# A two-layer interaction network on one core: six product slots, ten products in three passes, and split and plain granules in turn

### Which function is being tuned?

```python
# ids (2048, 39), 39 tables with rows of 16; e: (2048, 39, 16)
e = jnp.stack([tbl_0[ids[:, 0]], ..., tbl_38[ids[:, 38]]], axis=1)

def _cin_layer(h, h0, W, b):
    z = jnp.einsum('bhd,bmd->bhmd', h, h0)
    z = z.reshape(z.shape[0], -1, z.shape[-1])
    y = jnp.einsum('oc,bcd->bod', W, z) + b[None, :, None]
    return jax.nn.relu(y)

y0 = _cin_layer(e, e, W0, b0)                  # W0 (128, 39*39)
next_hidden, direct0 = (y0[:, :64, :], y0[:, 64:, :])
direct1 = _cin_layer(next_hidden, e, W1, b1)   # W1 (128, 64*39)
z = jnp.sum(jnp.concatenate([direct0, direct1], axis=1), axis=-1)
h = jnp.concatenate([z, dense_ctx], axis=1)    # (2048, 208)
h = jnp.maximum(h @ W_top1 + b_top1, 0.0)      # 512
h = jnp.maximum(h @ W_top2 + b_top2, 0.0)      # 256
y = h @ W_top3
```

### Which lines change?

The ring has six slots. Layer 1 has eight units instead of seven (four of three blocks, four of two); four of them, 10 blocks in all, are split and 10 are plain. Layer 0's one-block unit is formed for both banks by one instruction. In each step VectorE forms the two split granules and then, in each bank in turn, the plain granule and the low of the split one; TensorE runs plain and split granules in turn. The high and low rings have nine banks, handed out by a table, instead of three slots of three. The sums of direct0 of a tile (64x128 on each half of the partitions) are moved by ScalarE and joined by VectorE in that tile, where before one move and one join of 64x2048 came in the last tile.

```diff
-UNITS1 = [[(0, 0), (1, 0), (2, 0)], [(0, 1), (1, 1), (2, 1)], [(0, 2), (1, 2), (2, 2)], [(0, 3), (1, 3), (2, 3)],
-          [(3, 0), (3, 1), (3, 2)], [(4, 0), (4, 1), (4, 2)], [(3, 3), (4, 3)]]
-SPLIT_AT0, SPLIT_AT1 = (), (1, 3, 5)
+UNITS1 = [[(0, j), (1, j), (2, j)] for j in range(RY)] + [[(3, j), (4, j)] for j in range(RY)]
+SPLIT_AT0, SPLIT_AT1 = (), (0, 2, 4, 6)
 MOST = 3
-S_FREE = ((1, 0, 2), NBANK * 4), ((4, 3), NBANK * 7)
+S_FREE = ((1, 0, 2), NBANK * 4), ((4, 3), NBANK * 8)
...
+def parts(unit):
+    return (tuple(range(NBANK)),) if len(unit) * NBANK <= MOST else tuple((q,) for q in range(NBANK))
+
+def granules(steps):
+    return [(unit, banks, split) for first, second in steps for unit, split in ((first, True), (second, False))
+            if unit is not None for banks in parts(unit)]
...
-NUNIT, NSPLIT = 5, 3
+NUNIT = 6
+SPLIT_BANKS = 9
+SPLIT_AT = (0, 3, 6, 0, 3, 5, 7, 3)
...
+def shares_banks(order):
+    unit = [unit for _, unit in split_granules(STEPS1)]
+    held = [set(range(at, at + len(one))) for at, one in zip(SPLIT_AT, unit)]
+    return max((n for n in range(order) if held[n] & held[order]), default=None)
...
# TensorE, a step of a layer
                     else:
-                        plains(False)
-                        split_passes(end)
+                        for n, m in zip(of_plain, of_split):
+                            plain_part(n, False)
+                            split_part(m, end)
...
# ScalarE, the highs
-                    if not isinstance(done.splits, int) or done.splits + order >= NSPLIT:
-                        act.wait_ge(splits_used, done.splits + (order + 1 - NSPLIT))
+                    if not isinstance(free, int) or free > 0:
+                        act.wait_ge(splits_used, free)
...
+            def move_sums0(i):
+                act.wait_ge(sums0, i + 1)
+                nc.scalar.activation(feat_b[H1:P, bass.ds(i * P, P)], direct0_sums[0:H1, :],
+                                     ACT.Copy).then_inc(sums0_moved, 1)
...
# VectorE, a step of a layer
                 for step, (split_unit, plain_unit) in enumerate(steps):
                     whole = []
-                    if split_unit is not None:
-                        arrived(split_unit)
-                        for q in range(NBANK):
-                            slot_free()
...
-                    arrived(plain_unit)
-                    for q in range(NBANK):
-                        slot_free()
-                        form(unit_ring[0:rows, (turn.units + formed) % NUNIT], plain_unit, q, left, right)
-                        formed += 1
+                    for granule in granules([(split_unit, plain_unit)]):
+                        unit, _, is_split = granule
+                        arrived(unit)
+                        slot_free()
+                        slot = unit_ring[0:rows, (turn.units + formed) % NUNIT]
+                        form(slot, granule, left, right)
+                        formed += 1
+                        recent.append(is_split)
+                        if is_split:
+                            splits += 1
+                            whole.append(slot[:, 0:len(unit), :])
+                            continue
                         plains += 1
...
+                        if whole:
+                            at = slice(SPLIT_AT[lows], SPLIT_AT[lows] + len(split_unit))
+                            dve.wait_ge(highs_formed, done.splits + (lows + 1))
+                            nc.vector.tensor_tensor(low_ring[0:rows, at, :], whole.pop(0),
+                                                    high_ring[0:rows, at, :].bitcast(F32),
                                                     ALU.subtract).then_inc(lows_formed, 1)
+                            lows += 1
...
-            def join_sums0():
-                dve.wait_ge(sums0_moved, 1)
-                nc.vector.tensor_tensor(feat_b[H1:P, :], feat_b[H1:P, :], direct0_sums[H1:P, :],
-                                        ALU.add).then_inc(feat_b_ready, 1)
+            def join_sums0(i):
+                dve.wait_ge(sums0_moved, i + 1)
+                own = feat_b[H1:P, bass.ds(i * P, P)]
+                nc.vector.tensor_tensor(own, own, direct0_sums[H1:P, :], ALU.add).then_inc(sums0_joined, 1)
...
-                layer1(i, L1_ODD, 1)
+                layer1(i, L1_ODD, 1, joins_of(i))
...
-            layer1(i, L1_LAST, 1, ((), (), (join_sums0,)), previous=STEPS1)
+            layer1(i, L1_LAST, 1, joins_of(i), previous=STEPS1)
```

More of the change, by code:

```diff
@@ L85 @@
 STEPS0, STEPS1 = steps_of(UNITS0, SPLIT_AT0), steps_of(UNITS1, SPLIT_AT1)
+def parts(unit):
[3 more added lines that the diff above has]
+            if unit is not None for banks in parts(unit)]
 REDUCE_AT = 1
 AHEAD = NBANK
-NUNIT, NSPLIT = 5, 3
+NUNIT = 6
+SPLIT_BANKS = 9
+SPLIT_AT = (0, 3, 6, 0, 3, 5, 7, 3)
+WT1_USED, FEAT_USED = 4, 1
 HID1, HID2 = 512, 256
@@ L103, in size @@
 def size(steps):
-    splits = sum(split is not None for split, _ in steps)
-    return Count(*(NBANK * n for n in (len(steps) + splits, len(steps), splits)))
+    formed = granules(steps)
+    splits = sum(split for _, _, split in formed)
+    return Count(len(formed), len(formed) - splits, splits)
 def kinds(steps):
-    return [split for first, _ in steps for split in ((False,) if first is None else (True, False))
-            for _ in range(NBANK)]
+    return [split for _, _, split in granules(steps)]
 def plus(*counts):
@@ L119, in split_granules @@
 def split_granules(steps):
[L121 to L126, removed]
+    return [(n + 1, unit) for n, (unit, _, split) in enumerate(granules(steps)) if split]
+def shares_banks(order):
+    unit = [unit for _, unit in split_granules(STEPS1)]
+    held = [set(range(at, at + len(one))) for at, one in zip(SPLIT_AT, unit)]
+    return max((n for n in range(order) if held[n] & held[order]), default=None)
 C0, C1 = size(STEPS0), size(STEPS1)
@@ L135 @@
 PER_TILE = plus(C0, C0, C1, C1)
-assert PER_TILE.units % NUNIT == 0 and PER_TILE.splits % NSPLIT == 0
+assert PER_TILE.units % NUNIT == 0 and C0.splits == 0 and C1.splits == len(SPLIT_AT)
 ALL = plus(*[PER_TILE] * TILES)
@@ L183, in interaction_kernel @@
         unit_ring = sb("unit_ring", [P, NUNIT, MOST, BANK])
-        high_ring = sb("high_ring", [P, NSPLIT, MOST, BANK], F32R)
-        low_ring = sb("low_ring", [P, NSPLIT, MOST, BANK], F32R)
+        high_ring = sb("high_ring", [P, SPLIT_BANKS, BANK], F32R)
+        low_ring = sb("low_ring", [P, SPLIT_BANKS, BANK], F32R)
         hidden = sb("hidden", [H1, COLS])
@@ L198, in interaction_kernel @@
         feat_b = sb("feat_b", [P, B])
-        direct0_sums = sb("direct0_sums", [P, B])
+        direct0_sums = sb("direct0_sums", [P, P])
         wt3_sb = sb("wt3_sb", [P, M2])
@@ L202, in interaction_kernel @@
         bt2_sb = sb("bt2_sb", [P, M2])
-        units_flat, highs_flat, lows_flat = (ring[:].rearrange("p g n c -> p (g n c)")
-                                             for ring in (unit_ring, high_ring, low_ring))
+        units_flat = unit_ring[:].rearrange("p g n c -> p (g n c)")
+        highs_flat, lows_flat = (ring[:].rearrange("p n c -> p (n c)") for ring in (high_ring, low_ring))
         w0_plain_in = units_flat[0:P0, 0:2 * len(PLAIN0) * OUT].rearrange("p (o n c) -> p o n c", o=2, c=OUT)
@@ L214, in interaction_kernel @@
         h2_sb = units_flat[:, M1 * BANK:(M1 + 2 * M2) * BANK].rearrange("p (b m c) -> p b m c", b=2, c=BANK)
-        assert ALL.splits % NSPLIT == 0
-        WT1, FEAT = MOST * BANK, MOST * BANK + 2 * BANK
+        H1_AT, FEAT_AT = 2 * BANK, (2 + M1) * BANK
+        assert 2 * HID1 <= H1_AT and FEAT_AT + 2 * BANK <= SPLIT_BANKS * BANK
         wt1_high, wt1_low = (flat[:, 0:2 * HID1].rearrange("p (a c) -> p a c", c=HID1)
                              for flat in (highs_flat, lows_flat))
-        feat_high, feat_low = (flat[:, WT1:FEAT].rearrange("p (a c) -> p a c", c=BANK)
+        feat_high, feat_low = (flat[:, FEAT_AT:FEAT_AT + 2 * BANK].rearrange("p (a c) -> p a c", c=BANK)
                                for flat in (highs_flat, lows_flat))
-        h1_high, h1_low = (flat[:, FEAT:FEAT + M1 * BANK].rearrange("p (m c) -> p m c", c=BANK)
+        h1_high, h1_low = (flat[:, H1_AT:FEAT_AT].rearrange("p (m c) -> p m c", c=BANK)
                            for flat in (highs_flat, lows_flat))
@@ L263, in interaction_kernel @@
         sums0_moved = sem("sums0_moved")
-        feat_b_ready = sem("feat_b_ready")
+        sums0_joined = sem("sums0_joined")
         head_weights_in = sem("head_weights_in")
@@ L426, in transpose_x, with plain, split @@
                 last.then_inc(x_transposed, 1)
-            def plain(acc, unit, q, weights, order, slot, rows, first, last):
+            def plain(acc, granule, weights, order, slot, rows, first, last):
+                unit, banks, _ = granule
                 for n, pair in enumerate(unit):
```

(115 more changed lines are left out.)

11 lines of the change are left out of this document (removed).

### What did one profiled run look like?

One profiled execution on the slowest core, in us unless ns is written; L12 is line 12 of the kernel. 1 busy time (PEld: TensorE's weight loads), 2 busy tenths in 40 slices (PEclk: granted clock), 3 DMA queues, 4 the chain that ended last, 5 costly groups with the idle time before them and its releaser, 6 DMA issues.

```text
span 1573.6 us, 14269 instructions
## 1 busy us (share of the span) xinstructions
PE 1460.9 (93%) x4320; PEld 806.7 (51%) x4320; DVE 1375.9 (87%) x898; ACT 498.2 (32%) x373; POOL 945.7 (60%) x643
## 2 busy tenths in 40 slices
PE   0189999999999999999999999999999999999999
PEld 0035555555555555555555555555555545555565
DVE  1168999999999999999999999999999999999972
ACT  0022333333232333233332333232323333333354
POOL 7788888888888586785858587685858500000000
PEclk9999999999999999999999999999999999999999
DMA  2579778766676777766766777667767766664500
GB/s 66 116 173 218 185 192 188 183 171 168 162 182 168 188 191 178 178 170 163 178 172 167 182 192 179 171 161 179 179 167 175 191 176 178 163 156 122 139 0 1
DMA packets 105992, 254.53 MB, mean 162 GB/s; under 512 B 19166, under 2 KB 47694, under 8 KB 105955
## 3 DMA queue, kind: packets, MB, share of 16 engines
q1 hardware_dynamic: 85524, 248.83, 60.9%
q0 software_dynamic: 20448, 5.45, 4.3%
HBM read 236.50 MB, written 17.70 MB: 162 GB/s over the span
## 4 chain that ended last, share of the span: by engine, by line
PE 66%; DVE 20%; issue 7%; POOL 2%; DMA 2%; ACT 0%; DVEq 0%; SPq 0%; ACTq 0%; POOLq 0%
PE ps L430 47%; PE ps L439 16%; DVE unit_ring L747 12%; DVE low_ring L792 8%; POOL emb L401 2%; DMA x_tiles<-x_rows 1%; PE ps_x L424 1%; PE ps L533 1%; DMA y_rows<-hidden 1%; PE ps L534 0%; PE ps L571 0%; PE ps L535 0%; PE ps_x L534 0%; PE ps_x L533 0%; PE ps_x L535 0%
## 5 line engine op out<-in xcount | busy, mean ns | idle before, releaser
L430 PE MATMUL ps<-unit_ring,w_sb 128*128 128x512 f32 (+1 forms) x2304 | 1014.6, 597 | 52.8 <-DVE unit_ring L747 50.6
L401 POOL DMA_INDIRECT emb<-in_tbl,ids_ring x624 | 936.6, 1501 | 203.9 <-issue 189.8
L747 DVE TENSOR_TENSOR unit_ring<-s_tiles,t_tiles 128x1536 f32<-128x1536 f32 (+1 forms) x448 | 730.0, 1678 | 73.2 <-PE ps L430 72.8
L430 PEld LDWEIGHTS ps<-unit_ring,w_sb 128*128 128x128 f32 (+1 forms) x2304 | 435.3, 191 | 580.2 <-issue 489.2
L611 ACT ACTIVATE high_ring<-unit_ring 128x1536 fp32r<-128x1536 f32 x192 | 285.6, 1488 | 716.4 <-DVE unit_ring L747 680.8
L792 DVE TENSOR_TENSOR low_ring<-unit_ring,high_ring 128x1536 fp32r<-128x1536 f32 x192 | 328.5, 1753 | 0.0
L747 DVE TENSOR_TENSOR unit_ring<-x_tiles 117x1536 f32<-117x1536 f32 (+1 forms) x192 | 255.8, 1401 | 74.2 <-DMA x_tiles<-x_rows 56.9
L439 PE MATMUL ps<-high_ring,w_high 128*128 128x512 f32 x576 | 264.1, 458 | 1.4 <-DVE low_ring L792 1.4
L439 PE MATMUL ps<-low_ring,w_high 128*128 128x512 f32 x576 | 225.5, 392 | 0.0
L439 PE MATMUL ps<-high_ring,w_low 128*128 128x512 f32 x576 | 224.6, 390 | 0.0
L641 ACT ACTIVATE direct<-ps,b_sb 128x1024 f32<-128x1024 f32 x32 | 66.2, 2069 | 241.9 <-PE ps L439 240.1
(11 more groups left out here) (39 smaller groups left out, 199.2 us busy)
## 6 DMA issues: line engine op xcount, KB each, us to landing
s_tiles<-x_rows SPq DMA_DIRECT2D x160, 512.0 KB, 10.2
x_tiles<-x_rows SPq DMA_DIRECT2D x160, 468.0 KB
t_tiles<-y_rows SPq DMA_DIRECT2D x128, 512.0 KB, 8.0
emb<-in_tbl,ids_ring POOLq DMA_INDIRECT x624
x_rows<-x_stage SPq DMA_DIRECT2D x32, 256.0 KB, 2.4
y_rows<-hidden SPq DMA_DIRECT2D x32, 256.0 KB, 6.0
x_tiles<-in_wt SPq DMA_DIRECT2D x2, 512.0 KB, 7.9
x_rows<-x_stage SPq DMA_DIRECT2D x16, 56.0 KB, 2.0
```

Of the source, the lines that this page charges most:

```text
L401: nc.gpsimd.indirect_dma_start(out=emb[i % EMBS][:, f * D:(f + 1) * D], out_offset=None, in_=tables[f], in_offset=bass.IndirectOffsetOnAxi ...
L430: mm = nc.tensor.matmul(acc[:, q * BANK:(q + 1) * BANK], weights[:, order.index(pair), :], unit_ring[0:rows, slot, n, :], start=(first and ...
L747: nc.vector.tensor_tensor(out[:, 0:len(unit), :], operand(left, [a for a, _ in unit]), operand(right, [b for _, b in unit]), ALU.mult).the ...
```

### How long did it take before?

| | |
|---|---|
| time, median of 3 (range) | 1578.34 us (1576.01 to 1580.6) |
| the profiled execution's own time | 1575.69 us |
| its span | 1573.6 us |
| PE busy | 1460.9 us (93%) |
| DVE busy | 1375.9 us (87%) |
| ACT busy | 498.2 us (32%) |
| POOL busy | 945.7 us (60%) |
| forming products (L747), DVE idle before it, ended by PE | 72.8 us (layer 1) |
| plain matmuls (L430), PE idle before them, ended by DVE | 50.6 us |
| chain that ended last | PE 66%, DVE 20%, issue 7% |
| granted TensorE clock | 0.998 |

### What was predicted before the run?

The prediction took TensorE to bound the kernel before, VectorE close behind. A half falling from 44.7 to 44.0 us gives 0.7 x 31 = 21 us, plus about 1 us for the join: 1556 us, range 1544 to 1576.

### Faster or slower?

The kernel now needs 2.2% less time.

The kernel after takes 1543.38 us, median of 4 (1540.53 to 1546.07), beside 1577.86 us (1576.01 to 1580.6) for the kernel before on the same chip: a ratio of 0.978, 95% interval 0.9766 to 0.9794, that is 34.5 us less. The profiled execution of the kernel after is the slowest of its four (1546.07 us, span 1544.1 us), that of the kernel before one of its faster ones, so the two traces have 29.5 us between them, and the rest is the spread of the executions.

The account below looks back on a forecast made before the run.

Parts of the forecast that it names:

- the prices: Costs per bank on TensorE: plain block 0.86 us, split 0.69; VectorE granules of three, two, one blocks: 1.67, 1.14, 0.61.
- What bounds the kernel before: Main loop before: TensorE bounds, 43.6 us of work in a 44.7 us half; VectorE close behind, 41.9 us.
- The work after: Each half after the change: TensorE 43.3 us; VectorE 43.3, or 43.6 with other small records.
- 44.0 us a half instead of 44.7: Main loop: the forecast time of half a tile after the change, with the gain coming from waits.
- what other small records add: VectorE in each half: an addition that raises its summed work from 43.3 to 43.6 us.
- stepped all granules through both engines: Main loop: walking the granules by these costs finds no full ring for VectorE; the odd half repays the even.
- A second term: All halves of the run: 0.7 us gained in each of 31 halves, 21 us.
- The join of 64x2048: Last tile: the join leaves it, a gain of about 1 us.
- hands the bound from TensorE to VectorE: Main loop: VectorE, at 43.6 us a half, becomes the bound; TensorE's work falls only 0.3 us, to 43.3.
- The slower side: Main loop: VectorE keeps 2.3 us of waits on top of 43.6, 45.9 us a half, 1615 us; slower, chance 0.09.

Follow-up runs that it names:

- the six experiments: Kernel after with: reach five, 1551.17 us; old order, 1541.21; both, 1563.23; nine split blocks, 1550.12; no direct1 reduction, 1538.04; one split-granule pass fewer, 1545.03.
- the four runs: Kernel after without one of the three passes of the first block of each split granule: 1545.03 us, median of four.

### Why the direction and the mechanism were right, and the size too small

**Main cause.** The gain is 34.5 us (1577.86 to 1543.38 us), and most of it is the end of the waits between VectorE and TensorE. Before, from 200 to 1400 us, VectorE was busy for 1135.6 us of the 1200 and TensorE for 1177.4; after, for 1199.1 and 1199.0. In a half of a tile VectorE's idle time went from 2.4 us to nothing while its work rose by 1.1, and the half went from 44.7 to 43.4 us. On TensorE 0.84 us of these 1.3 is idle time that ended, and 0.34 is the work that the tenth split block saves, by the prices. The waits of the kernel before, from 200 to 1400 us and then in one half, VectorE's at the start of a layer 1 and TensorE's near its end:

```profile
DVE unit_ring L747 <- PE ps L430: 64.8, 80, 0.8
PE ps L430 <- DVE unit_ring L747: 22.6, 28, 1.1
```

```profile
641.12 1.76 DVE L747 TENSOR_TENSOR unit_ring<-s_tiles,t_tiles 128x1536 f32<-128x1536 f32 x1 [0.78 <-PE ps L430]
...
648.85 1.76 DVE L747 TENSOR_TENSOR unit_ring<-s_tiles,t_tiles 128x1536 f32<-128x1536 f32 x1 [0.82 <-PE ps L430]
...
661.20 5.42 PE L430 MATMUL ps<-unit_ring,w_sb 128*128 128x512 f32 x12 [0.54 <-DVE unit_ring L747]
671.81 3.70 PE L430 MATMUL ps<-unit_ring,w_sb 128*128 128x512 f32 x8 [1.09 <-DVE unit_ring L747]
```

Added in the old order, the sixth slot is the largest single part. "Reach" is how many granules VectorE may be ahead of the last one whose slot is free again. The four combinations of ring reach and order, all with the finer cut, the ten split blocks and the sums tile by tile, took:

| | reach of five | reach of six |
|---|---|---|
| old order in a step | 1563.23 us | 1541.21 us |
| new order in a step | 1551.17 us | 1543.38 us (the kernel after) |

The kernel after was timed apart from the other three, beside 1577.86 us for the kernel before where they had 1578.01. With the old order the sixth slot is worth 22.0 us, with the new order 7.8. The new order is worth 12.1 us with five and nothing that shows with six: the two cure the same wait. That VectorE has to form granules ahead during layer 0, where TensorE needs 2.57 us for a plain granule of three blocks and VectorE 1.67, is what both serve. The other 14.8 us (1578.01 to 1563.23) come from the finer cut, the ten split blocks and the sums together. The tenth split block, taken back alone in the finished kernel, costs 6.7 us (1550.12 us with nine); how much of the 14.8 us it is was not measured. What the cut by itself brings with the old ring was not separated. Nor was a six-slot ring tried on the old cut, whose 40 granules of a tile don't divide by six; so these shares hold for the new cut.

**What bounds the kernel before.** The prediction had TensorE at 43.6 us of wait-free work in a half and the period at 44.7, with 2.3 us of idle time on VectorE. That held: most of the missing 1.1 us was TensorE (22.6 us idle in 1200, 0.84 a half) waiting for a VectorE that had earlier waited for it (64.8 us in 1200, 2.4 a half).

**The work after.** The prediction's sums were 43.3 us for TensorE and 43.3 for VectorE. Both are right to 0.1 us: with nothing but a reduction taken from VectorE, so that TensorE was full, a half took 43.2 us, and with VectorE full it takes 43.4. The prices behind them held too: a plain block 0.86 us, a split block 0.69, VectorE's operations 1.67 and 1.14 us. VectorE's full duration, 1.76 us for 1536 elements, fits the formula (N + 151)/0.96 that the Trainium skill, VectorE: DVE Perf Modes, section "The TRN2 errata", gives for a float32 tensor_tensor, 1757 ns; but in a chain these traces show a start every 1.67 us, and a sum by that formula would have been 2.6 us a half too high, by estimate (29 operations of 0.09 us). The Trainium skill, FP8 and Floating Point Precision, section "TensorE Precision Notes", gives true float32 four passes through the array; the trace agrees: by estimate four times 512 columns at 2.4 GHz are 853 ns, beside the 0.86 us measured.

**The step that failed** is the term "44.0 us a half instead of 44.7". It was 43.3 of summed work, raised to 43.6 for "what other small records add", and to 44.0 with nothing in the rows behind it, though the prediction had stepped all granules through both engines at these prices and found no full ring. The measured half is 43.4: almost nothing was to be added, because VectorE is idle for 0.9 us in 1200. Over 31 halves that is 18 us too little gain.

**A second term was mis-sized the other way, and hid part of the first.** The gain of a half was taken for all of 31 halves. Between the start of the first layer 1 and the last low the traces differ by 1407.5 - 1377.2 = 30.3 us, not by 1.3 x 30 = 39. The ends of the pipeline are no steady state. In the first tile's first layer 1 the kernel before has no wait on VectorE that could end, and the kernel after has a new one: VectorE waits there for a high copy, which stands behind ScalarE's copy of the next tile's transposed input:

```profile
122.20 0.60 ACT L621 ACTIVATE x_stage<-ps_x 128x512 f32<-128x512 f32 x1 [6.46 <-PE ps_x L440]
...
124.51 1.76 DVE L820 TENSOR_TENSOR low_ring<-unit_ring,high_ring 128x1536 fp32r<-128x1536 f32 x1 [4.23 <-ACT high_ring L637]
```

In the last tile it waits 1.52 us more for such a copy. In the traces of the six experiments the first of these waits is 1.1 to 5.0 us. The two traces are 29.5 us apart, 5 us less than the medians, so the size of this term is known only roughly.

**The join of 64x2048**, priced at 1 us, brought nothing by itself. From the last low to the end the kernel before takes 62.75 us and the kernel after 61.76, but with the old order put back, and the join still done tile by tile, it takes 63.6; with the new order and a reach of five it takes 61.8. So the 1 us comes from the order of the last step. In the kernel before the join ended at 1513.2 us, and the reduction that closes the loop waited until 1519.1 for ScalarE all the same.

**The bound moved, but not simply to VectorE.** The prediction said that the change hands the bound from TensorE to VectorE. It made them level to 0.2 us: 43.4 us of work in a half for VectorE and 43.2 for TensorE. With VectorE's 2.2 us reduction of direct1 left out of each tile, 35 us of work, the kernel took 1538.04 us, 5 us less; with 57 us of TensorE's passes left out it took 1545.03 us, no less.

**The slower side** that was named, VectorE keeping its 2.3 us of waits on top of the larger work (1615 us), didn't come: those waits were the ring's, and with six slots they are gone although VectorE's work rose (64.8 us of waits for TensorE between 200 and 1400 us before, none after).

The predicted time was 1556 us, and the lower end of the range of 1544 to 1576 lies 0.6 us above the measured median. Where such a step-through finds no wait, the centre belongs at the summed work, 43.3 to 43.4 us a half. That alone would have given about 1537 us, 1578 - 31 x 1.3 - 1, nearly 7 us too low: the first and last tiles and the join have to be priced too.

### What carries over to other kernels?

Where two engines are within a few per cent of each other and both show idle time, count the wait-free work of each: if it lies under the period, the loss may be in the buffer between them, and a slot more can win more than work taken away (here 22.0 us in the old order and 7.8 in the new, beside 5 us for 35 us of work). The place to look is the stage in which the consumer is slower than the producer; there the producer must be able to run ahead by what the next stage needs. Once both engines are full, work taken from one alone brings almost nothing. As long as one of them still has idle time, moving work to it pays even at a bad rate: here 1.07 us more on VectorE for 0.34 us less on TensorE gained 6.7 us.

### What did the runs show of the hardware that was not expected?

- VectorE ran 1199.1 of 1200 us while its instructions took and gave semaphores to two other engines: a wait that is already met cost nothing that shows between two operations, whose starts stay 1.67 us apart (1536 elements) or 1.135 us (1024).
- Switching TensorE between float32 and fp32r matmuls at every granule cost nothing that shows: 4.64 us for a plain and a split granule of three blocks, the same as the sum of their spacings, and the old order, with half as many switches, is 2.2 us apart and not slower (1541.21 and 1543.38 us).
- With TensorE at 1166 us busy of 1200, the mean granted clock in the four runs was 0.985 to 0.990, where it was 0.996 to 0.998 in the kernel after; why, no run shows.
